# Delta mixer: queries, keys and values projected for two chunks at a time in fp32r, half a pair ahead, with the unit diagonal laid by GpSimd

### What is the reference?

```python
qkvz = hidden @ w_qkvz.T                       # per key head: q 128, k 128, v 256, z 256 columns
xc = conv1d(concat(q, k, v), conv_w, causal, 4 taps); q, k, v = split(silu(xc))
q = q * rsqrt(sum(q*q) + 1e-6); k = k * rsqrt(sum(k*k) + 1e-6)
def step(S, (qt, kt, vt, gt, bt)):             # S: 128 x 128 for each value head
    S = S * exp(gt)
    delta = (vt - kt @ S) * bt
    S = S + outer(kt, delta)
    return S, (qt * 128 ** -0.5) @ S
o = scan(step, 0, ...)
xf = o * silu(z)
xn = xf * rsqrt(mean(xf*xf) + 1e-6) * norm_weight
x = x + xn @ w_out.T
```

### What does the change do?

- q, k and v of a pair are projected together: for each of 4 feature blocks and each of 4 slices of the input, one product of 512 columns, made of three fp32r matmuls (high x high, high x low, low x high) in place of plain float32 matmuls of 256 columns. z stays in plain float32. The high and low parts of x are made by GpSimd (one copy of 128 x 2048, four subtractions of 128 x 512), those of the weights by ScalarE and GpSimd once per head.
- v of the next pair is projected in the first part of a pair; q and k of the pair after it in its last part. z fills the levels 2 to 5.
- The convolution works on two chunks (128 x 512) at once, 12 steps on VectorE spread between the levels, none at the start of a pair.
- GpSimd copies the identity into Tt after the last use of the old Tt; VectorE then lays level 0 over it by one `copy_predicated`, in place of a multiply and an add.
- At the end of a pair VectorE does `normalised(B)` before `add_up(A)`; ScalarE does the squares of B before the work for the next pair.
- Some buffers share memory or serve both flights (g_hi, g_lo, conv; d in At, o in T, junk in d_end).

```diff
 # GpSimd
-            def chunk_of_x(f, c, before):
-                pool.wait_ge(s["pz"], before)
-                pool.sem_inc(s["gate"], 1)
-                pool.tensor_copy(f.x_cur[:, :, :, :], xT[:, :, :, bass.ds(c * P, P)]).then_inc(s["xcur"], 1)
+            def split_x(q, c):
+                pool.wait_ge(s["pj"], 4 * q)
+                pool.sem_inc(s["gate"], 1)
+                pool.tensor_copy(x_hi[:, :, :, :], xT[:, :, :, bass.ds(c * P, 2 * P)]).then_inc(s["xhi"], 1)
+                pool.wait_ge(s["xhi"], q + 1)
+                for k in range(KD):
+                    pool.sem_inc(s["gate"], 1)
+                    pool.tensor_tensor(x_lo[:, k, :, :], xT[:, k, :, bass.ds(c * P, 2 * P)], x_hi[:, k, :, :],
+                                       ALU.subtract).then_inc(s["xlo"], 1)
+            def plain_x(q, c):
+                pool.wait_ge(s["pz"], 2 * q)
+                pool.sem_inc(s["gate"], 1)
+                pool.tensor_copy(x_cur[:, :, :, :], xT[:, :, :, bass.ds(c * P, 2 * P)]).then_inc(s["xcur"], 1)
+            def unit_diagonal(f, m):
+                pool.wait_ge(f.s["pd"], m)
+                pool.sem_inc(s["gate"], 1)
+                pool.tensor_copy(f.Tt[:, :, :], ident[:, :].rearrange("p (u t) -> p u t", u=1).to_broadcast([P, U, P])
+                                 ).then_inc(f.s["diag"], 1)
...
-                if not last:
-                    chunk_of_x(B, 1 if turn else c + 3, 2 * m + 2)
                 if ahead:
-                    chunk_of_x(A, 0 if over else 2 if turn else c + 4, 2 * m + 3)
+                    c2 = 0 if over else 2 if turn else c + 4
+                    split_x(m + 2, c2)
+                    if over:
+                        low_weights(h + 1)
+                    plain_x(m + 2, c2)
+                unit_diagonal(A, m + 1)
                 rsqrt_of_output(A, m)
+                unit_diagonal(B, m + 1)
                 rsqrt_of_output(B, m)
 # ScalarE, in a pair
                 solved(B, m)
                 output_T(A, m)
-                if not last:
-                    first_taps(B, m + 1, 2 * m + 3)
-                    silu_z(A, m + 1)
                 mean_square(B, m)
-                if not last:
-                    copy_z(B, m + 1, 2 * m + 3)
+                if ahead:
+                    copy_raw(1, m + 2)
 # VectorE
-                dve.wait_ge(f.s["pd"], m)
-                dve.tensor_tensor(f.Tt[:, :, :], f.At[:, :, :], joins[:, 0:1, :].to_broadcast([P, U, P]),
-                                  ALU.mult).then_inc(f.s["T"], 1)
-                dve.wait_ge(f.s["T"], TN * m + 1)
-                dve.tensor_tensor(f.Tt[:, :, :], f.Tt[:, :, :],
-                                  ident[:, :].rearrange("p (u t) -> p u t", u=1).to_broadcast([P, U, P]),
-                                  ALU.add).then_inc(f.s["T"], 1)
+                dve.wait_ge(f.s["diag"], m + 1)
+                dve.sem_inc(s["dve_gate"], 1)
+                dve.copy_predicated(half(f.Tt, 0, 1), first_part[:, :].rearrange("p (a n) -> p a n", n=1),
+                                    half(f.At, 0, 1)).then_inc(f.s["T"], 1)
...
-                    convolve(B, 2 * m + 3, 1)
                 mean_square(B, m)
+                normalised(B, m)
                 add_up(A, m, c)
-                normalised(B, m)
-                if not last:
-                    convolve(B, 2 * m + 3, 2)
-                    convolve(B, 2 * m + 3, 3)
 # TensorE
-                for k in ks:
-                    mm = pe.matmul(bank[i][:, 2 * part:2 * part + 2, :], w_cur[:, k, col:col + P],
-                                   f.x_cur[:, k, :, :], start=(k == 0), stop=(k == KD - 1))
+                for wt, xt in ((w_hi, x_hi), (w_hi, x_lo), (w_lo, x_hi)):
+                    mm = pe.matmul(flat(bank[i % 2]), wt[:, k, i * P:(i + 1) * P],
+                                   xt[:, k, :, :].rearrange("p b t -> p (b t)"),
+                                   start=(k == 0 and wt is w_hi and xt is x_hi), stop=(k == KD - 1 and wt is w_lo))
...
                 tokens(A, m)
-                qk(A, 0, ALL)
+                v(0, LOW)
                 if not first:
                     project_out(B, m - 1)
                 products(A, m)
                 decays(B, m)
                 tokens(B, m)
-                qk(A, 1, ALL)
+                v(0, HIGH)
                 turn_back(A, m, 0)
                 products(B, m)
                 level_x(A, m, 0)
-                v(A, 0, LOW)
+                v(1, [0])
                 level_y(A, m, 0)
-                v(A, 0, HIGH)
+                v(1, [1])
                 turn_back(A, m, 1)
-                v(A, 1, LOW)
+                v(1, [2])
                 level_x(A, m, 1)
-                v(A, 1, HIGH)
+                v(1, [3])
```

More of the change, by code:

```diff
@@ L1153, in rsqrt_of_output, with pair @@
                 pool.tensor_tensor(f.rn[:, :], f.ssq_eps[:, :], mhalf[:, :], ALU.pow).then_inc(f.s["rn"], 1)
-            def pair(h, mm, start=False, turn=False, last=False, over=False, ahead=True):
+            def pair(h, mm, start=False, over=False, turn=False, ahead=True):
                 m, c = h * PAIRS + mm, 2 * mm
@@ L1188, in _, with high_weights @@
             pair(KH - 1, PAIRS - 2, ahead=False)
-            pair(KH - 1, PAIRS - 1, last=True, ahead=False)
+            pair(KH - 1, PAIRS - 1, ahead=False)
         @block.scalar
         def _(act):
-            def head_weights(h):
+            def high_weights(h):
                 act.wait_ge(s["w"], 16 * (h + 1))
-                act.wait_ge(s["pz"], h * CHUNKS)
-                act.copy(w_cur[:, :, :], w_load[:, :, :]).then_inc(s["wcp"], 1)
+                act.wait_ge(s["pj"], 4 * h * PAIRS)
+                act.copy(w_hi[:, :, :], w_load[:, :, :]).then_inc(s["whi"], 1)
             act.wait_ge(s["const"], 16 * 8)
@@ L1321, in output_T, with pair @@
                                ).then_inc(f.s["xnT"], 1)
[L1323 to L1329, removed]
+            def pair(h, mm, first=False, start=False, over=False, turn=False, last=False, ahead=True):
                 m = h * PAIRS + mm
-                if turn:
-                    head_weights(h + 1)
                 decay(A, m)
@@ L1611, in add_up, with pair @@
                                       ).then_inc(f.s["acc"], 1)
-            def pair(h, mm, first=False, start=False, turn=False, last=False):
+            def pair(h, mm, first=False, start=False, over=False, turn=False, last=False, ahead=True):
                 m, c = h * PAIRS + mm, 2 * mm
@@ L1632, in pair @@
                 matrices(B, m)
-                level(A, m, 1)
-                level(B, m, 0)
-                for i in range(2, LV):
-                    level(A, m, i)
-                    if i > 2 and not last:
-                        convolve(A, 2 * m + 2, i - 2)
-                    level(B, m, i - 1)
+                steps = {(1, 0): [(0, 1)], (1, 1): [(1, 1), (0, 2)], (2, 0): [(1, 2)], (2, 1): [(0, 3), (1, 3)],
+                         (3, 0): [(2, 1)], (3, 1): [(2, 2)], (4, 0): [(3, 1)], (4, 1): [(2, 3), (3, 2)],
+                         (5, 0): [(3, 3)], (5, 1): []}
+                for i in range(1, LV):
+                    for f in flights:
+                        level(f, m, i - f.i)
+                        if not last:
+                            for feature, tap in steps[i, f.i]:
+                                convolve(feature, tap, m + 1)
                 right_side(A, m)
-                if not last:
-                    halo(2 * m + 3)
                 to_the_end(A, m)
                 level(B, m, LV - 1)
+                if over:
+                    head_taps(h + 1)
+                elif ahead:
+                    halo(m + 2)
                 new_state(A, m, h)
@@ L1674, in _ @@
             head_taps(0)
-            for f in flights:
-                if f.i > 0:
-                    halo(f.i)
-                dve.wait_ge(s["halo"], f.i + 1)
+            dve.wait_ge(s["halo"], 1)
+            for i in range(4):
                 for tap in range(1, TAPS):
-                    convolve(f, f.i, tap)
+                    convolve(i, tap, 0)
+            halo(1)
             log_decays(A, 0, 0, 0)
@@ L1683, in _ @@
             with dve.Fori(0, KH - 1) as h:
-                with dve.Fori(1, PAIRS - 1) as mm:
+                with dve.Fori(1, PAIRS - 2) as mm:
                     pair(h, mm)
+                pair(h, PAIRS - 2, over=True)
                 pair(h, PAIRS - 1, turn=True)
                 pair(h + 1, 0, start=True)
-            with dve.Fori(1, PAIRS - 1) as mm:
+            with dve.Fori(1, PAIRS - 2) as mm:
                 pair(KH - 1, mm)
-            pair(KH - 1, PAIRS - 1, last=True)
+            pair(KH - 1, PAIRS - 2, ahead=False)
+            pair(KH - 1, PAIRS - 1, last=True, ahead=False)
             end = KH * PAIRS - 1
@@ L1731, in project_part @@
[L1731 to L1743 removed]
+            LOW, HIGH = range(KD // 2), range(KD // 2, KD)
@@ L1750, in decays @@
```

(56 more changed lines are left out.)

261 lines of the change are left out of this document (149 added, 112 removed).

### Where does the old version spend its time?

The page is one execution under the profiler, slowest core; times in us unless marked ns, Lnnn a source line. Parts: engine busy times, 40 slices in busy tenths (PEclk is TensorE's granted clock), DMA queues, the critical chain, the costliest instruction groups (busy, mean ns, idle before and its releaser), DMA issues. The chain is left out here.

```text
span 3977.5 us, 57381 instructions
## 1 busy us (share of the span) xinstructions
PE 3679.3 (93%) x19830; PEld 2912.3 (73%) x19830; DVE 2155.0 (54%) x4759; ACT 1703.8 (43%) x4092; POOL 500.7 (13%) x342
## 2 busy tenths in 40 slices
PE   5997999996899999999999999999999997799998
PEld 2434787883778778788788787787787885687787
DVE  6773555553564554554655645645545554455454
ACT  3342223221554554555555545545545543322321
POOL 1123003000011111111110111101101100301200
PEclk8998999998999999999999999999999999899999
DMA  4003103012000000000000000000000000212110
GB/s 155 22 21 117 43 32 126 33 36 89 17 1 0 23 1 1 23 1 1 23 1 1 23 1 1 23 1 1 23 1 1 17 11 27 102 42 85 64 53 32
DMA packets 56731, 126.25 MB, mean 32 GB/s; under 512 B 2864, under 2 KB 4016, under 8 KB 55472
## 3 DMA queue, kind: packets, MB, share of 16 engines
q1 hardware_dynamic: 56496, 123.26, 8.7%
HBM read 98.09 MB, written 25.17 MB: 31 GB/s over the span
## 5 line engine op out<-in xcount | busy, mean ns | idle before, releaser
L1734 PE MATMUL banks<-b_x_cur,b_w_cur 128*128 128x256 f32 x2048 | 526.4, 386 | 7.9 <-ACT b_w_cur L1196 7.1
L1555 DVE COPY_PREDICATED b_Tt<-b_new_part,banks 128x256 f32<-128x256 uint8 x320 | 157.8, 493 | 672.6 <-PE banks L1806 672.6
L895 PE MATMUL banks<-f_x_hi,f_w_hi 128*128 128x512 f32 x1024 | 408.5, 399 | 38.8 <-ACT f_silu L764 20.3
L895 PE MATMUL banks<-f_x_lo,f_w_hi 128*128 128x512 f32 x1024 | 406.6, 397 | 0.0
L895 PE MATMUL banks<-f_x_hi,f_w_lo 128*128 128x512 f32 x1024 | 406.4, 397 | 0.0
L1734 PEld LDWEIGHTS banks<-b_x_cur,b_w_cur 128*128 128x128 f32 x2048 | 356.3, 191 | 48.5 <-issue 8.4
L1292 ACT COPY b_em<-banks 128x256 f32<-128x256 f32 x320 | 120.5, 377 | 547.5 <-PE banks L1792 547.5
L1792 PE MATMUL banks<-b_T,b_At 128*128 128x128 f32 x2560 | 345.5, 278 | 0.5 <-ACT b_T L1283 0.5
L1806 PEld LDWEIGHTS banks<-b_Tt,b_em 128*128 128x128 f32 x2560 | 332.0, 191 | 17.6 <-ACT b_em L1292 1.1
L1471 DVE SCALAR_TENSOR_TENSOR b_conv<-b_raw,b_taps,b_conv 128x256 f32<-128x256 f32 x768 | 335.0, 501 | 9.6 <-ACT b_conv L1233 9.6
L1806 PE MATMUL banks<-b_Tt,b_em 128*128 128x128 f32 x2560 | 338.0, 275 | 0.9 <-ACT b_em L1292 0.6
(11 more groups left out here) (256 smaller groups left out, 6623.2 us busy)
## 6 DMA issues: line engine op xcount, KB each, us to landing
f_x_tok<-rows SPq DMA_DIRECT2D x16, 1024.0 KB, 7.3
b_w_load<-in_b_qkvz SPq DMA_DIRECT2D x8, 1536.0 KB, 7.2
f_stage<-in_ffn_gate SPq DMA_DIRECT2D x8, 1024.0 KB, 6.5
f_stage<-in_ffn_up SPq DMA_DIRECT2D x8, 1024.0 KB, 7.5
f_stage<-in_ffn_down SPq DMA_DIRECT2D x8, 1024.0 KB, 4.9
f_x_res<-rows SPq DMA_DIRECT2D x8, 1024.0 KB, 5.6
f_part<-f_x_res SPq DMA_DIRECT2D x8, 1024.0 KB, 4.3
f_x_res<-f_part SPq DMA_DIRECT2D x8, 1024.0 KB, 5.6
```

Source lines behind the costliest of these rows:

```text
L895: mm = pe.matmul(bank, w[:, b, kind, cols], x[:, k, :], start=(k == 0 and i == 0), stop=(k == KD - 1 and i == 2))
L1555: dve.copy_predicated(half(f.Tt, i + 1, 1), new_part[:, i, :].rearrange("p (a n) -> p a n", n=LEVELS[i + 1]), half(f.right, i + 1, 1)).the ...
L1734: mm = pe.matmul(bank[i][:, 2 * part:2 * part + 2, :], w_cur[:, k, col:col + P], f.x_cur[:, k, :, :], start=(k == 0), stop=(k == KD - 1))
```

### How fast was the old version?

| what | value |
|---|---|
| median of 3 runs | 3978.43 us |
| the profiled execution | 3979.25 us, its span 3977.5 us |
| TensorE busy over the span | 3679.3 us (93%) |
| TensorE busy from 1500 to 2500 us (14 pairs of the delta mixer, 71.4 us each) | 961.85 us, granted clock 1.00 |
| VectorE, ScalarE, GpSimd busy in the same 1000 us | 550.60, 529.61, 124.90 us |
| one level's `copy_predicated` on VectorE (L1555, 320 of them) | 493 ns mean |
| its duration at level 0, and at a later level | 0.72 us, 0.43 us |
| one convolution step on VectorE (L1471, 128 x 256), start to start | 0.43 us |

### Did it help?

The edit saved 1.7% of the run time.

| | before | after |
|---|---|---|
| median | 3979.05 us (3974.97 to 3980.59, 4 runs) | 3910.66 us (3907.96 to 3914.43, 4 runs) |
| ratio | | 0.9828, 95% interval 0.9813 to 0.9843 |
| profiled execution's span | 3977.5 us | 3912.5 us |
| an undisturbed pair | 72.4 us | 70.2 us |

The change made the kernel 68 us faster. The first view is GpSimd's timeline: the power for the output of B comes once a pair, so the distance of two of them is a pair's period. These are the two kernels, before first (start us, us, engine, line, operation, [idle before]).

The account below looks back on a forecast made before the run. TensorE, busy 961.85 of 1000 us, was taken to bound the delta mixer. Gains of 2.8 us a pair, about 87 us over 31 pairs, less 16 us contention and 8 us preparation, took 3978 to 3915 us, range 3880 to 3960.

Parts of the forecast that it names:

- TensorE loses 2.9 us of work in a pair, but not all of it is gained: Projections of q, k and v: 13.8 us of float32 instructions become 10.9 us of fp32r matmuls per pair, gained only in part.
- 0.6 us in the eight places between steps: Pieces between steps of a level shrink from 0.87 to 0.68 us; waits replace most, about 0.6 us counted for eight places.
- 0.65 us at the end of a pair, 1.6 us up to A's first transposes: Shorter latency chain at a pair's end and start: convolution steps leave, B's squares come earlier; gains 0.65 and 1.6 us.
- Two operations of 0.69 us become one of about 0.7 us: Latency chain at the pair's start and end: two successive operations of 0.69 us replaced by one of about 0.7 us.
- GpSimd's wide copies stop VectorE, 0.5 us a pair: Double-width copies of x on GpSimd beside the levels' copies hold VectorE up: 0.5 us a pair, 16 us taken off.
- The preparation before the first pair: Ahead of the first pair, longer preparation of x and weights: 8 us taken off the gain.

### Why was the prediction right?

The prediction was 3915 us in a range of 3880 to 3960, and 3910.66 us came. The measured cause: an undisturbed pair fell from 72.4 to 70.2 us, and 31 such steps make 68 us. Two parts made nearly all of it. With plain float32 put back in the changed kernel it took 3939 us, and with the diagonal put back on VectorE 3943 us, 28 and 35 us more than the change as it is. With both and the old order at the end put back it took 3973 us, against 3978 us of the kernel before: the moves of projections and convolution gave 4 us on balance, the order at the end nothing.

**"TensorE loses 2.9 us of work in a pair, but not all of it is gained": right.** TensorE is shown busy 96% of the time before and 97% after, so one expects its work to count in full. It does not. The float32 matmuls put back cost 3.1 us of TensorE time a pair and lengthened it by 1.03 us. The rest hides in the latency of other engines: the work between two steps of a level only fills the time that a copy on ScalarE or VectorE takes. Between the first two transposes of A two such fillers shrink by 0.38 us together, and TensorE's step is 0.04 us shorter; from there to B's first transposes two more shrink by as much, and 0.31 us is gained. (The pair itself was misread before the change: 71.4 us is 1000 us over 14, while the four pairs of a head took 73.4 us in the mean. The sum does not use it.)

**"0.6 us in the eight places between steps": somewhat low.** The starts of TensorE's steps in two pairs laid side by side give 0.35 us in the first levels and 0.56 us in the last part.

**"0.65 us at the end of a pair, 1.6 us up to A's first transposes": too high in sum and partly for a wrong reason.** Together 2.25 us were forecast, 1.59 us came. One part stood behind it that I named, the shorter VectorE chain. What I credited to the end, an earlier start of B's output transposes, has no value of its own: with VectorE's old order put back in the changed kernel they came 0.58 us later and the kernel took 3910.4 us, the same. In the kernel before, the new order alone made it 18 us slower, because a convolution tap then sat ahead of the sum of A on VectorE. What comes before A's first transposes is largely moved from one wait to the next. And these transposes are not the only gate: with GpSimd's masked decay of B moved behind its next operation they came 0.38 us earlier, but the pair stayed at 70.24 us, since B's product of keys and queries, which follows them, then waited for ScalarE's sums of squares.

**"Two operations of 0.69 us become one of about 0.7 us": right for B, not for A, and the largest single gain.** For B the one operation takes 0.74 us. For A it takes 1.12 us, beside GpSimd's masked decay of B. In the kernel before, the diagonal alone was worth 17 us, in the changed one 35 us. The difference is a collision that the two-operation form meets in the changed kernel: its multiply runs beside GpSimd's masked decay and takes 1.27 us, where it took 0.69 us in the kernel before, behind the decay's end. That is 0.58 us a pair, 18 us in all by estimate; no run tested it alone.

**"GpSimd's wide copies stop VectorE, 0.5 us a pair": right in kind, wrong in the operation, and too dear.** While GpSimd made its cast of 128 x 2048 (1.89 us), a level's `copy_predicated` from PSUM took its usual 0.44 us. What was held up were VectorE operations with both inputs in SBUF: two convolution steps took 3.28 us in place of 1.41 us during GpSimd's subtractions, and the level's copy queued behind them. The other wide copy held a convolution step to 1.53 us, for which nothing waited. With the subtractions cut to 4 columns a pair gained 0.28 us and the kernel 8 us. The Trainium skill, "SBUF — State Buffer", section "Who interferes with whom", says that a VectorE instruction with two SBUF inputs contends with a GpSimd instruction that reads SBUF, and one with at most one such input, outside the two-port modes, does not; the trace agrees, with 3.28 against 1.41 us on one side and the 0.44 us on the other.

**What the sum left out, and what cancelled.** The copy of a head's weights on ScalarE, 2.76 us at the start of each head's last pair, made that pair 74.6 us long; in the changed kernel a smaller copy (1.91 us) lies among the levels of the pair before it, and the last pair takes 70.2 us. With the copy narrowed in the kernel before it took 13 us less. I had not priced it. Against it, the loop over heads: ScalarE waits for issue after its jump back, 2.3 to 2.5 us before and 2.6 to 2.7 us after. The pair behind the jump was 1.7 us longer than the others before and 2.7 to 4.1 us after, 9 us more in all over six heads. These rows show it, before and then after; the jump was there in both, but TensorE's wait behind it grew from 1.22 to 2.53 us. That the kernel before reached the jump with more work in hand is my reading and was not tested.

```profile
1980.16 1.28 ACT L1254 ACT_TABLE_LOAD   x1 [2.34 <-issue]
...
1982.79 3.70 PE L1854 MATMUL banks<-b_o_cur,b_em_i 128*128 128x512 f32 x8 [1.22 <-ACT b_em_i L1320]
```

```profile
1952.41 0.59 ACT L1271 COPY b_raw<-banks 128x512 f32<-128x512 f32 x1 [2.90 <-PE banks L1782]
...
1955.56 1.28 ACT L1301 ACT_TABLE_LOAD   x1 [2.56 <-issue]
...
1958.17 3.70 PE L1906 MATMUL banks<-b_o_cur,b_em_i 128*128 128x512 f32 x8 [2.53 <-ACT b_em_i L1368]
```

Writing out one more pair of each head in the kernel before, so that the inner loop runs a single turn, changed nothing (ratio 1.0002). The preparation before the first pair was put at 8 us; in the traces the first pair ends 4.3 us later. So the total came within 5 us of the forecast partly by luck: a term that was left out (13 us) met the one that the loop took (9 us), and an overrated contention met an overrated stretch. The steady pair, 2.3 us forecast net of contention and 2.2 us measured, is what was really predicted, and in it too the parts were off and cancelled.

Not settled: why two of six heads lose 4.1 us and the others 2.7 us at the loop; and the move of the loop's jump to a place where ScalarE has time to spare was not tried. The contention's price with everything moved away from GpSimd was not tried either.

### What carries over to other kernels?

A TensorE that is shown 96% busy can still be held by latency: in a chain of copy and matmul, work taken out of a filler is worth something only where no copy ends later than the filler does; here a third of it. Lay two steady periods side by side, step by step, and look for the gate at which earlier gains vanish; work ahead of it pays nothing, and behind it the next gate may stand close. When a part's price differs between two kernels (17 and 35 us here), compare the durations of its own operations in both traces first: a changed schedule can lay them beside another engine's work. Work given to an idle GpSimd should be placed beside VectorE operations that read PSUM, not beside those with both inputs in SBUF.

### What did the runs show of the hardware?

- A VectorE operation of 4 columns took 1.23 us beside GpSimd's 1.28 us one; a `copy_predicated` with source and mask in SBUF took 1.12 us beside GpSimd and 0.74 us without; a multiply of two SBUF inputs, 128x512, took 1.27 us beside GpSimd's masked decay and 0.69 us without. A level's `copy_predicated`, with its source in PSUM, took 0.44 us beside a GpSimd cast and 0.43 us without.
- An fp32r matmul of 512 columns follows the last after 0.23 us, a float32 instruction of 256 columns after 0.22 us, and a float32 matmul is two instructions: for 512 columns three fp32r products cost 0.68 us where float32 costs 0.87 us.
- After the jump back of the outer loop ScalarE and VectorE wait 2.1 to 2.7 us for issue, in both kernels; the inner loop, with one turn or with two, shows no such wait.
